# Attention in query tiles with 128 and 192 keys, with the sums taken by the exponentials

## The edit

A pair's three tiles are cut in another way. X0 holds the images of the first batch and the second half of its text, X1 the same of the second batch in the other order, and TA the first halves of both texts. A row of X0 or X1 scores 128 keys for each head and a row of TA 192, as the window reaches 60 tokens at most; four steps of six now have 128 keys and two have 192. The exponentials give their sums along the keys (accum_out); VectorE inverts these and spreads them over 128 columns, TensorE turns that once a step (RB), ScalarE copies it, and VectorE multiplies the results with it as it takes them from the bank. The values lose the column of ones, eight heads lie in 128 partitions, and the turns TT and ONT go. FILLS, FIRST, LAST, the masks, the copies of values and the places of routing follow the new tiles. The core of the diff:

```diff
-T0, T1, TI = 0, 1, 2
+X0, X1, TA = 0, 1, 2
 
 
 FILLS = {
-    (0, "A"): [("TT", T1, -1)], (0, "B"): [("K", T1, 0)], (0, "C"): [("ONT", T1, -1), ("RK", 0, -2)],
-    (1, "A"): [("Q", T1, 0)], (1, "B"): [("FC", T1, -1)], (1, "C"): [("XT", T0, 1)],
-    (2, "A"): [("TT", TI, -1)], (2, "B"): [("V", T1, 0)],
-    (2, "C"): [("ONT", TI, -1), ("XT", T1, 1)],
-    (3, "A"): [("Q", TI, 0)], (3, "B"): [("FC", TI, -1)], (3, "C"): [("K", T0, 1), ("XT", TI, 1)],
-    (4, "A"): [("TT", T0, 0)], (4, "B"): [("K", TI, 1)], (4, "C"): [("ONT", T0, 0), ("Q", T0, 1)],
-    (5, "A"): [("V", T0, 1)], (5, "B"): [("FC", T0, 0), ("V", TI, 1)], (5, "C"): [("IMG", 0, 2)],
+    (0, "A"): [("V", X0, 0)], (0, "B"): [("K", X1, 0)], (0, "C"): [],
+    (1, "A"): [("Q", X1, 0)], (1, "B"): [("FC", X1, -1)], (1, "C"): [],
+    (2, "A"): [("V", X1, 0)], (2, "B"): [("FC", TA, -1)], (2, "C"): [("XT", X0, 1)],
+    (3, "A"): [("Q", TA, 0)], (3, "B"): [("XT", X1, 1), ("K", X0, 1)], (3, "C"): [("XT", TA, 1)],
+    (4, "A"): [("K", TA, 1)], (4, "B"): [("FC", X0, 0)], (4, "C"): [("Q", X0, 1), ("V", TA, 1)],
+    (5, "A"): [], (5, "B"): [("RK", 0, -1)], (5, "C"): [("IMG", 0, 2)],
 }
 
 
-FIRST = [("IMG", 0, 0), ("XT", 0, T0), ("XT", 0, T1), ("K", 0, T0), ("Q", 0, T0), ("K", 0, T1), ("Q", 0, T1),
-         ("XT", 0, TI), ("K", 0, TI), ("V", 0, T0)]
-
-
-LAST = [("TT", NP - 1, T1), ("PV", STEPS - 2), ("TR", STEPS - 1, 0), ("TR", STEPS - 1, 1), ("PV", STEPS - 1),
-        ("ONT", NP - 1, T1), ("RK", NP - 2, 0), ("TT", NP - 1, TI), ("FC", NP - 1, T1), ("ONT", NP - 1, TI),
-        ("FC", NP - 1, TI), ("RK", NP - 1, 0)]
+FIRST = [("IMG", 0, 0), ("XT", 0, TA), ("K", 0, TA), ("V", 0, TA), ("XT", 0, X0), ("K", 0, X0), ("Q", 0, X0),
+         ("XT", 0, X1)]
+
+
+LAST = [("FC", NP - 1, X1), ("PV", STEPS - 2)] + [("TR", STEPS - 1, g) for g in range(4)] + \
+    [("RB", STEPS - 1, 0), ("PV", STEPS - 1), ("FC", NP - 1, TA), ("RK", NP - 1, 0)]
...
 def halves(k):
 
-    return 4 if k % 6 < 4 else 2
+    return 2 if k % 6 < 4 else 4
...
+                if kind == "RB":
+                    pe.wait_ge(rinv_ready, P + 1)
+                    last = nc.tensor.transpose(ps[:, 0:128], rwide[:, P % 2, :], eye)
                 if kind == "FC":
-                    await_drained(pe, ("ONT", P, t))
+                    await_drained(pe, ("PV", 6 * P + 2 * t))
+                    await_drained(pe, ("PV", 6 * P + 2 * t + 1))
...
-                if kind == "TT":
-                    k = 6 * P + 2 * t
-                    await_drained(pe, ("PV", k))
-                    await_drained(pe, ("PV", k + 1))
-                    for c in range(4):
-                        last = nc.tensor.transpose(ps[:, 128 * c:128 * c + 128], oT[:, t, c, :], eye)
-                if kind == "ONT":
-                    await_drained(pe, ("TT", P, t))
-                    for k in range(2):
-                        last = nc.tensor.transpose(ps[:, 128 * k:128 * k + 128], on[:, t, 128 * k:128 * k + 128], eye)
...
-                lo, n = (0, 384) if t < TI else (384, 256)
+                lo, n = M_AT[t], 256 if t < TA else 384
                 wait(pe, exped, 4 * k)
-                if k == 4:
-                    pe.wait_ge(set_dve, 5)
+                if k in (2, 4):
+                    pe.wait_ge(set_dve, 4 + k // 2)
                 for c in range(4):
                     for g in range(4):
                         r = slice(32 * g, 32 * g + 32)
                         mm(S[g][32 * c:32 * c + 32, 0:n], eye_b[r, 32 * g:32 * g + 32], mask_rows[r, c, lo:lo + n],
                            start=True, stop=False)
                 await_drained(pe, ("Q", P, t))
-                if t < TI:
-                    await_drained(pe, ("K", P, t))
-                    await_drained(pe, ("K", P, TI))
-                    for g in range(4):
-                        r = slice(32 * g, 32 * g + 32)
-                        mm(S[g][:, 0:384], qT[r, m, 128 * t:128 * t + 128], z[r, t, m, :], start=False, stop=True)\
-                            .then_inc(scored, 1)
-                else:
-                    for odd_head in range(2):
-                        for g in range(4):
-                            r = slice(32 * g, 32 * g + 32)
-                            for b in range(2):
-                                o, q = slice(64 * b, 64 * b + 64), qT[r, m, 256 + 64 * b:320 + 64 * b]
-                                if odd_head:
-                                    last = mm(S[g][o, 128:256], q, z[r, b, m, 192:320], start=False, stop=True)
-                                else:
-                                    ev = z[r, b, m, 0:256].rearrange("p (a n) -> p a n", a=2)[:, :, 0:64]
-                                    mm(S[g][o, 0:128].rearrange("p (a n) -> p a n", a=2), q, ev, start=False,
-                                       stop=False)
-                            if odd_head:
-                                last.then_inc(scored, 1)
+                for i in (t, TA) if t < TA else ():
+                    await_drained(pe, ("K", P, i))
+                for g in range(4):
+                    r = slice(32 * g, 32 * g + 32)
+                    for half in range(2):
+                        q = qT[r, m, 128 * t + 64 * half:128 * t + 64 * half + 64]
+                        o = S[g][64 * half:64 * half + 64, 0:n]
+                        if t < TA:
+                            keys = z[r, :, t, m, 64 * half:64 * half + 128]
+                            last = mm(o.rearrange("p (a n) -> p a n", a=2), q, keys, start=False, stop=True)
+                        else:
+                            last = mm(o.rearrange("p (a n) -> p a n", a=2), q, z[r, :, half, m, 0:192], start=False,
+                                      stop=True)
+                    last.then_inc(scored, 1)
...
-                for s in range(2):
-                    heads = [(2 * s + i, jj, 32 * (2 * i + jj)) for i in range(2) for jj in range(2)]
-                    if t < TI:
-                        for g, jj, r in heads:
-                            mm(ps[r:r + HD + 1, 128 * s:128 * s + 128], v[:, t, V_TXT + jj, 4 * m + g, :],
-                               probT[:, g, 256 * jj:256 * jj + 128], start=True, stop=True)
-                        for g, jj, r in heads:
-                            left = V_LEFT_ODD if jj else V_LEFT_EVEN
-                            last = mm(ps[r:r + HD + 1, 128 * s:128 * s + 64], v[:, t, left, 4 * m + g, :],
-                                      probT[:, g, 128:192], start=False, stop=True, skip_group_check=True)
-                    else:
-                        for b in range(2):
-                            for g, jj, r in heads:
-                                lo = 128 * s + 64 * b
-                                last = mm(ps[r:r + HD + 1, lo:lo + 64],
-                                          v[:, b, V_IMG_ODD if jj else V_IMG_EVEN, 4 * m + g, :],
-                                          probT[:, g, 128 * jj + 64 * b:128 * jj + 64 * b + 64], start=True, stop=True)
+                for half in range(2):
+                    o = slice(64 * half, 64 * half + 64)
+                    for jj in range(2):
+                        if t < TA:
+                            b, var, chunk = t, jj + (V_IT if half == t else V_TT), jj
+                        else:
+                            b, var, chunk = half, jj + (V_IT if half == jj else V_TT), 2 * jj
+                        for g in range(4):
+                            c = VW * var + 2 * HD * (4 * m + g)
+                            last = mm(ps[32 * g:32 * g + 32, o], v[:, b, c:c + 2 * HD],
+                                      probT[:, g, 128 * chunk + 64 * half:128 * chunk + 64 * half + 64],
+                                      start=(jj == 0), stop=(jj == 1 and t < TA), skip_group_check=True)
+                    for jj in range(2 if t == TA else 0):
+                        for g in range(4):
+                            c = VW * (V_LEFT_ODD if jj else V_LEFT_EVEN) + 2 * HD * (4 * m + g)
+                            last = mm(ps[32 * g:32 * g + 32, o], v[:, half, c:c + 2 * HD],
+                                      probT[:, g, 128 + 64 * half:192 + 64 * half], start=False, stop=(jj == 1),
+                                      skip_group_check=True)
...
-        order += turns(k - 1, False) + fills(P, j, "B") + turns(k - 1, True) + fills(P, j, "C")
+        order += turns(k - 1, False) + fills(P, j, "B") + turns(k - 1, True)
+        order += ([("RB", k - 1, 0)] if k else []) + fills(P, j, "C")
...
-                    last = a_(prob[:, k % 2, g, c], S[g][:, c], ACT.Exp, bias=nmax[:, g, i:i + 1])
+                    last = a_(prob[:, k % 2, g, c], S[g][:, c], ACT.Exp, bias=nmax[:, g, i:i + 1],
+                              accum_out=sums[:, k % 2, 2 * g + i:2 * g + i + 1])
                 last.then_inc(exped, 1)
...
-            def values_out(k):
-                key = ("PV", k)
-                t, m = divmod(k % 6, 2)
```

(218 more changed lines are left out.)

160 lines of the change are left out of this document (66 added, 94 removed).

## What the kernel has to compute

```python
h = concatenate([tok(x, W, b), txt], axis=1)          # (16, 192, 256)
h = h + attn(layernorm(h)); h = h + ffn(layernorm(h))
# attn: 16 heads of 16, width w = floor(24 + 96*sigmoid(signal))
scores = einsum("bhqd,bhkd->bhqk", q, k) / 4
scores = where(abs(i - j) <= w // 2, scores, -1e30)   # so at most 60 tokens apart
out = einsum("bhqk,bhkd->bhqd", softmax(scores), v)
out = einsum("bhqd,hdk->bhqk", out, W_o) ... @ Wfc + bfc
# ffn: top-1 expert: gate * (gelu(x @ W1[e] + b1[e]) @ W2[e] + b2[e])
```

## Baseline

| | before |
|---|---|
| median of 3 runs | 567.9 us (566.61 to 569.32) |
| the profiled execution | 568.92 us, span 566.8 us, mean granted clock 0.984 |
| TensorE matmuls busy in the span | 530.2 us, 94% |
| VectorE / ScalarE / GpSimd busy | 304.0 / 261.3 / 211.5 us |
| from 100 to 200 us: TensorE, VectorE, ScalarE | 95.13, 81.80, 61.24 us of 100 |
| from 340 to 560 us: TensorE, VectorE, ScalarE | 212.24, 47.72, 68.40 us of 220 |

### Profiler output for the unedited kernel

The page is one execution under the profiler, slowest core; times in us unless marked ns, Lnnn a source line. Parts: engine busy times, 40 slices in busy tenths (PEclk is TensorE's granted clock), DMA queues, the critical chain, the costliest instruction groups (busy, mean ns, idle before and its releaser), DMA issues.

```text
span 566.8 us, 16453 instructions
## 1 busy us (share of the span) xinstructions
PE 530.2 (94%) x6071; PEld 444.4 (78%) x6072; DVE 304.0 (54%) x907; ACT 261.3 (46%) x842; POOL 211.5 (37%) x299
## 2 busy tenths in 40 slices
PE   6989999999999999998999899999999999999992
PEld 3767778678677676785867698889999999999981
DVE  4666787977978878879888636211111111111110
ACT  1356575564755755646656744243222333223330
POOL 5640254452642734616444236422222222222211
PEclk8989999999999999999999999999999999999997
DMA  7381311323123113331157321785555556555100
GB/s 252 112 324 43 108 45 28 103 43 96 53 45 110 41 29 104 44 110 40 26 172 254 140 94 39 248 319 188 197 197 204 202 197 204 197 193 205 60 12 0
DMA packets 28048, 71.99 MB, mean 127 GB/s; under 512 B 9599, under 2 KB 15744, under 8 KB 22738
## 3 DMA queue, kind: packets, MB, share of 16 engines
q1 hardware_dynamic: 22274, 58.24, 31.4%
q0 software_dynamic: 4736, 11.31, 6.6%
q10 hardware_dynamic: 976, 1.58, 0.9%
HBM read 59.22 MB, written 10.59 MB: 123 GB/s over the span
## 4 chain that ended last, share of the span: by engine, by line
PE 75%; DVE 13%; ACT 5%; issue 2%; DMA 1%; POOL 1%; SPq 0%; DVEq 0%; POOLq 0%
PE bank L864 19%; PE bank L879 19%; PE bank L663 6%; PE bank L773 5%; PE bank L649 4%; PE bank L668 3%; ACT prob L966 3%; PE bank L749 3%; DVE nmax L1171 3%; PE bank L796 3%; PE bank L701 3%; PE bank L741 2%; DMA w_sb<-in_patches 1%; PE bank L778 1%; PE bank L800 1%
## 5 line engine op out<-in xcount | busy, mean ns | idle before, releaser
L966 ACT ACTIVATE prob<-bank,nmax 128x192 f32<-128x192 f32 (+1 forms) x384 | 130.2, 429 | 85.1 <-DVE nmax L1171 85.1
L1040 ACT ACTIVATE hidT<-bank,w_sb 128x128 f32<-128x128 f32 x248 | 70.7, 368 | 150.1 <-PE bank L864 146.2
L864 PEld LDWEIGHTS bank<-tokT,w_sb 128*128 128x128 f32 x992 | 115.6, 192 | 3.7 <-issue 2.2
L864 PE MATMUL bank<-tokT,w_sb 128*128 128x128 f32 x992 | 116.3, 275 | 1.8 <-DVE probT L1180 1.1
L879 PE MATMUL bank<-w_sb,hidT 128*128 x496 | 112.8, 380 | 2.8 <-DVE y_sb L1406 2.8
L879 PEld LDWEIGHTS bank<-w_sb,hidT 128*128 128x128 f32 x496 | 91.7, 190 | 14.8 <-issue 3.7
L1171 DVE TENSOR_REDUCE nmax<-bank 128x2 f32<-128x384 f32 (+1 forms) x192 | 84.8, 504 | 20.9 <-PE bank L749 17.1
L1567 POOL DMA_INDIRECT out<-y_sb,tmeta x31 | 31.1, 1004 | 140.5 <-DVE y_sb L1406 137.3
L773 PE MATMUL bank<-cst,prob 128*128 128x128 f32 x384 | 57.8, 283 | 4.1 <-ACT probT L973 3.1
L1313 DVE COPY tokT<-bank 128x256 f32<-128x256 f32 x29 | 12.3, 424 | 87.0 <-PE bank L829 86.9
L773 PEld LDWEIGHTS bank<-cst,prob 128*128 128x128 f32 x384 | 42.4, 141 | 16.2 <-ACT probT L973 5.7
(11 more groups left out here) (200 smaller groups left out, 704.7 us busy)
## 6 DMA issues: line engine op xcount, KB each, us to landing
w_sb<-in_w SPq DMA_DIRECT2D x31, 1028.0 KB, 4.6
w_sb<-in_w SPq DMA_DIRECT2D x8, 1024.0 KB, 5.0
rows_scratch<-hx SPq DMA_DIRECT2D x16, 256.0 KB, 2.3
w_sb<-in_patches SPq DMA_DIRECT2D x1, 2304.0 KB, 8.1
h<-in_txt SPq DMA_DIRECT2D x16, 128.0 KB, 5.6
rows_scratch<-hx SPq DMA_DIRECT2D x16, 128.0 KB, 2.4
b_bc<-in_b SPq DMA_DIRECT2D x1, 1024.0 KB, 10.4
w_sb<-in_w_tok ACTq DMA_DIRECT2D x2, 384.0 KB, 4.6
```

The costliest lines, as they stand in the source:

```text
L864: last = mm(up_ps[r][n][:, 128 * (f % 4):128 * (f % 4) + 128], w1_sb[:, c, k * FF + 128 * f:k * FF + 128 * f + 128], tokT[:, r, k, :], sta ...
L966: last = a_(prob[:, k % 2, g, c], S[g][:, c], ACT.Exp, bias=nmax[:, g, i:i + 1])
L1040: last = a_(hidT[:, r, f, :], up_ps[r][n][:, 128 * (f % 4):128 * (f % 4) + 128], ACT.Gelu, bias=w1_sb[:, c, 2 * FF + f:2 * FF + f + 1])
```

## Expected

Attention was taken as bound by TensorE's own work, then by the loop of scores, maxima and exponentials. Saving 2.0 us per pair, 16 over eight, less some VectorE loss, plus 1 us of tail, gave 554 us, between 532 and 582.

## On the chip

New time over old: 1.0559, so slower.

| | before | after |
|---|---|---|
| median of 4 runs | 568.61 us (566.61 to 569.34) | 600.67 us (596.71 to 602.91) |
| ratio, 95% interval | | 1.0559 (1.0522 to 1.0596): slower |
| span of the profiled execution, mean granted clock | 566.8 us, 0.984 | 599.3 us, 0.958 |
| first masks of the first step | 24.44 us | 27.37 us |
| attention, from there to the head of its 48th step | 290.9 us | 321.7 us |

The account below looks back on a forecast made before the run.

Parts of the forecast that it names:

- 2.0 us less for each pair of batches: Attention: six steps of a pair total 35.6 us instead of 37.6, 16 us less over eight pairs.
- The six steps come to 5.4, 5.1, 5.1, 6.9, 6.8 and 6.3 us.: Forecast lengths of the six attention steps of a pair, 35.6 us together.
- gives some of it back: VectorE, 82% busy and with more small instructions, loses part of the 16 us saving; no size given.
- forecast wait for the copied input of TA: One step: TA's keys, projected ahead of the scores, wait for a ScalarE copy made after its exponentials, about 1.7 us.
- Half of 0.22 us for each sum.: ScalarE exponentials: each delivered sum estimated at 0.1 us, half a tiny instruction's 0.22 us; 0.8 us per step.
- TensorE's floor falls to 33.7 us.: TensorE in attention: fewer turns save 2.9 us and shorter scores 1 us, leaving about 33.7 us per pair.
- The strongest way to the other side: Attention: sums cost the full 0.22 us each, 1.8 us per step; about 39.2 us per pair, 581 us; slower overall 0.3.
- the tail: The kernel's tail, forecast to get shorter by a microsecond.

## Afterwards

### Why the prediction was wrong

The forecast was 554 us, by 2.0 us less for each pair of batches; the kernel took 600.67 us. The main cause is a wait that the forecast put at nothing. A pair of batches is six steps, and the change moved the routing of the pair before from the end of the sixth step to the end of the fourth. There VectorE waits 4.43 us for the routing logits, because GpSimd issues three table writes of about 1 us each ahead of them; the fifth step's keys and maxima stand behind the wait in VectorE's order, and TensorE runs dry. With these writes alone moved behind the logits the kernel took 577.25 us: 23.4 of the 32 us were this wait. The second pair, which has routing but no table writes yet, has no such stall in the changed kernel itself (fifth step 6.05 us, in the third to sixth pairs 10.6 to 11.1). Before the change the writes stood ahead of the logits too, but VectorE read the logits 12 us after they were ready. GpSimd also begins its work for a pair some 5 us later now, as the statistics that it waits for come a step later; what share of the wait that has was not run. With the writes moved and the exponentials' sums left out as well the kernel took 565.82 us, 0.55% less than before the change: wait and sums are more than the whole loss, and the gain that was forecast stayed away even so.

- "The six steps come to 5.4, 5.1, 5.1, 6.9, 6.8 and 6.3 us." This is the step that failed: it has no term for the wait for the routing logits. It added up TensorE's matmuls, ScalarE's exponentials and one wait for a copy, but VectorE only as a share of busy time (82% before), which "gives some of it back". The steps took 6.9, 4.85, 5.9, 6.7 to 6.9, 11.0 and 9.0. Second and fourth were right, the fourth with its forecast wait for the copied input of TA (6.9). The fifth was missed by 4 us for the routing: with the table writes moved it took 6.06 to 6.16 us, and the sixth 8.2 to 8.5. First and sixth were too low in any case: TensorE alone was busy for 5.9 us in the first (5.4 forecast) and for 7.1 in the sixth (6.3 forecast), in the fourth pair with the writes moved.
- The stall cost about twice its idle time. In the fourth pair TensorE idled 1.15 and 1.77 us, and the granted clock fell to 0.50, which is 1.2 GHz, until 184.0 us: query projections took 2.08 us for 1.06, values 1.97 for 1.05, scores 1.57 for 0.90, together 2.6 us more. That pair took 44.5 us, and 38.7 without the wait. The Trainium skill, "TensorE: Matmul & The Clock Gate", section "What's actually happening", tells of these two levels, half rate for an idle array and full rate for a busy one; the trace agrees, with 0.50 in and after the idle piece and 1.00 once TensorE had worked again. Over the stretches from 100 to 200 and from 200 to 300 us the granted clock was 0.95 and 0.93, and 1.00 in both with the writes moved.
- "Half of 0.22 us for each sum." The size was about right: the reads are instructions of 0.222 us, and with them an exponential comes every 0.343 us, not every 0.263 as the last four do in a step of before, so 0.08 us more for the 0.1 forecast. Leaving the sums out, with the wait gone, saved 11.4 us; the forecast's 0.8 us for each of 48 steps would be 38 if every step were bound by that loop, which they are not.
- "TensorE's floor falls to 33.7 us." As a level this was about right: over the third to sixth pairs TensorE was busy for 34.3 us a pair with the writes moved, and for 33.9 without the sums. But it had been 36.3 before, so the change took 2.1 to 2.4 us of work and not the 3.9 of the forecast, and no pair came down to its floor. Without the wait and without the sums a pair still took 37.5 to 37.8 us, 36.5 in the second. Part of the gap has a number: placing the tokens now stands ahead of the maxima of a pair's first step, and that step took 6.9 us, and 5.7 in the second pair, where no tokens are placed yet. But with both the placing and the taking of values behind the maxima the kernel took 584.98 us, 7.7 us more than with the writes moved alone, since TensorE then waited for the bank of the values; the placing by itself was not moved. Taking the results 1.3 us sooner in the sixth step moved the waits and changed nothing (577.94 us). What binds these steps stays open: neither of the two reorderings of VectorE helped.
- The strongest way to the other side was named as the sums at their full price (581 us). The time did end on that side, but the sums were not its main cause: they cost 11.4 us, the wait 23.4.
- The start grew by 2.9 us, which was not forecast, and the tail shrank by 1.2 us where 1 had been said.

### What to carry to other kernels

When a change moves a small operation to another step, write down for each engine what stands behind it in that engine's order, and when its input is ready on the engine that makes it: a 0.2 us reduction cost 23 us here because maxima that feed everything stood behind it. Count the slack too: a costly order on another engine can be harmless only because its result is read 12 us late. A shorter busy time on the fullest engine is worth something only in steps where nothing else comes last; before adding up a saving, add up the chain through the other engines too, with the waits for banks. And an idle time on TensorE can be paid a second time in clock, as 2.9 us of it were here.

### What the runs showed of the hardware

- A sum delivered by an exponential is a second ScalarE instruction of 0.222 us that overlaps the exponential: a group of both came every 0.343 us with 128 keys, an exponential alone every 0.263 us. The Trainium skill has such a split for VectorE ("VectorE: DVE Perf Modes", section "Two Vector instructions with no wait between them": an operation that also writes its accumulator is two instructions); this trace shows it on ScalarE.
- TensorE idled for 1.15 us up to 175.8 and for 1.77 us up to 178.2. Within the second piece the granted clock fell: 0.84 from 177.0 to 177.5 us, then 0.50 until 184.0 us, though TensorE was busy throughout from 178.5 us on; from 184.3 us it was 1.00.
